# Householder rows spread over 64 partitions by DMA instead of by TensorE, in a four-block transformer kernel

## What was changed

The matmul and the copy go. In their place SP issues a transfer that reads row c of `AT`, from column c on, 64 times over and writes it to all 64 partitions of `BC`. ScalarE squares from `BC` in SBUF, and GpSimd and VectorE wait for the transfer too. In the model such a transfer lands 2.0 us later than its size alone says. And SP's transfers are now laid down as the steps of the other engines are, with a queue for each semaphore, by readiness.

```diff
-            name = "dma" if lane.name == "sp" else "table" if st.kind in TABLES else id(st.sem)
+            name = "table" if st.kind in TABLES else id(st.sem)
...
-            return wire.land(st.kb, at) if st.kb else at + (FILL if st.lane is pe else 0.0)
+            return (wire.land(st.kb, at) + (2.0 if st.kind == "hh_row" else 0.0)) if st.kb else at + (FILL if st.lane is pe else 0.0)
...
             for j in range(D):
-                yield from slot(rP)
-                _, c, pf = rP.take()
-                m = do(pe, "hh_mm", 0.1 + (C - j) * 0.0017, c=j, j=c, src=last, free=pf)
+                r = do(sp, "hh_row", 0.1, incs=16, c=j, src=last)
                 yield
-                a = do(act, "hh_row", 0.95, incs=2, c=j, j=c, src=m, free=last if j else None)
-                rP.free[c] = [a]
+                a = do(act, "hh_norm", 0.5, c=j, src=r)
                 yield
-                p = do(pool, "hh_root", 2.0, incs=5, c=j, src=a, half=hp, free=last if j else None)
+                p = do(pool, "hh_root", 2.0, incs=5, c=j, row=r, src=a, half=hp, free=last if j else None)
                 yield [p]
-                d = do(dve, "hh_step", 1.4, incs=4, c=j, src=a, root=p, at=p_in)
+                d = do(dve, "hh_step", 1.4, incs=4, c=j, row=r, src=a, root=p, at=p_in)
...
-            def hh_mm(st):
-                c = st["c"]
-                q.wait_ge(consts, st["src"], st["free"])
-                e.matmul(bank(st)[0:D, 0:C - c], IDF[0:D, c:c + 1].broadcast_to([D, D]), AT[:, c:C], start=True, stop=True).then_inc(st.sem)
...
-            def hh_row(st):
+            def hh_norm(st):
                 c = st["c"]
-                q.wait_ge(st["src"], st["free"])
-                e.activation(BC[:, c:C], bank(st)[0:D, 0:C - c], ACT.Copy).then_inc(st.sem)
-                e.activation(SQ[:, c:C], bank(st)[0:D, 0:C - c], ACT.Square, scale=2.0, accum_out=N2[:, 0:1]).then_inc(st.sem)
+                q.wait_ge(st["src"])
+                e.activation(SQ[:, c:C], BC[:, c:C], ACT.Square, scale=2.0, accum_out=N2[:, 0:1]).then_inc(st.sem)
...
+            def hh_row(st):
+                c = st["c"]
+                q.wait_ge(st["src"])
+                e.dma_start(BC[:, c:C], AT[c:c + 1, c:C].unsqueeze(1).broadcast_to([1, D, C - c])).then_inc(st.sem, 16)
```

More of the change, by code:

```diff
@@ L25 @@
 LAT, FILL, TAB = 0.08, 0.15, 1.3
-SIZES = dict(x_in=295, w_in=442, cond_in=345, w2_in=442, w_back=1400, w_keep=1400, g1_in=147, g2_in=295, tv_in=295, tv_out=295, out=295, v_in=640, wp1_in=350, p_in=74)
+SIZES = dict(x_in=295, w_in=442, cond_in=345, w2_in=442, w_back=1400, w_keep=1400, g1_in=147, g2_in=295, tv_in=295, tv_out=295, out=295, v_in=640, wp1_in=350, p_in=74, hh_row=37)
 AHEAD = 3
@@ L1668, in _ @@
             work = dict(cond_mm=cond_mm, cond_T=cond_T, xb_T=xb_T, qkv_mm=qkv_mm, tqk_T=tqk_T, t_top_mm=t_top_mm, t_top_T=t_top_T, t_s=t_s, t_av=t_av, t_bc=t_bc, t_proj=t_proj, qk_T=qk_T, top_mm=top_mm, top_T=top_T, s_mm=s_mm, av=av, o_T=o_T, proj_mm=proj_mm,
-                        gate_mm=gate_mm, up_mm=up_mm, down_mm=down_mm, pairs=pairs, hh_mm=hh_mm, v_T=v_T, v_gram=v_gram, n_T=n_T, n_sq=n_sq,
+                        gate_mm=gate_mm, up_mm=up_mm, down_mm=down_mm, pairs=pairs, v_T=v_T, v_gram=v_gram, n_T=n_T, n_sq=n_sq,
                         p_mm=p_mm, p_T=p_T, z_mm=z_mm, u_mm=u_mm, u_T=u_T, m_mm=m_mm, zr_mm=zr_mm, r_mm=r_mm)
@@ L1971, in hh_step @@
                 g, rt, w = (HS[:, k:k + 1] for k in range(3))
-                q.wait_ge(st["src"], st["at"], st["root"].at(4), (st.sem, st.first) if st.first else None)
+                q.wait_ge(st["src"], st["row"], st["at"], st["root"].at(4), (st.sem, st.first) if st.first else None)
                 e.tensor_tensor_reduce(out=HQ[:, j:C], in0=bc, in1=aj, scale=1.0, scalar=0.0, op0=ALU.mult, op1=ALU.add, accum_out=w).then_inc(st.sem)
@@ L2222, in _ @@
                         tv=tv, tq=tq, tk=tk, t_top_out=t_top_out, t_out=t_out, t_exp=t_exp, q_hi=q_hi, k_hi=k_hi, v=v, qt=qt, kt=kt, ot=ot, top_out=top_out, exps=exps, g_exp=g_exp, gelu=gelu,
-                        hh_row=hh_row, wu_hi=wu_hi, m_out=m_out, zr_out=zr_out)
+                        hh_norm=hh_norm, wu_hi=wu_hi, m_out=m_out, zr_out=zr_out)
             for st in act.steps:
@@ L2308, in hh_root @@
                 first, nb = BC[:, st["c"]:st["c"] + 1], NB[:, st["c"]:st["c"] + 1]
-                q.wait_ge(st["src"], st["half"], st["free"])
+                q.wait_ge(st["src"], st["row"], st["half"], st["free"])
                 e.tensor_scalar(N2[:, 2:3], first, 0.0, 0.5, ALU.is_ge, ALU.subtract).then_inc(st.sem)
@@ L2432, in out_ @@
                 e.dma_start(out_v[:, 2 * b:2 * b + 2, :], OUT[st["i"]]).then_inc(st.sem, 16)
-            work = dict(c_in=cin, x_in=x_in, p_in=pin, cond_in=cond_in, cond_out=cond_out, w_in=w_in, w2_in=w2_in, w_keep=w_keep, w_back=w_back, g1_in=g1_in,
+            work = dict(hh_row=hh_row, c_in=cin, x_in=x_in, p_in=pin, cond_in=cond_in, cond_out=cond_out, w_in=w_in, w2_in=w2_in, w_keep=w_keep, w_back=w_back, g1_in=g1_in,
                         g2_in=g2_in, top_row=top_row, wp1_in=wp1_in, tv_out=tv_out, tv_in=tv_in, t_row=t_row, v_in=v_in, u_dup=u_dup, out=out_)
```

## The program it belongs to

```python
U, _ = jnp.linalg.qr(P)                 # P: 288 x 64
R = _rotation(cond, W, b)               # expm of a skew 64 x 64 matrix per batch
z = jnp.einsum('btn,nd->btd', x, U)
z_rot = jnp.einsum('btd,bde->bte', z, R)
x_rot = x + jnp.einsum('btd,nd->btn', z_rot - z, U)
```

## The kernel as it stood

| | before |
|---|---|
| time of the runs, median (us) | 1424.22 |
| time of the profiled execution (us) | 1423.26 |
| its span in the trace (us) | 1421.4 |
| PE busy (us, share) | 1337.6, 94% |
| DVE, ACT, POOL busy (us) | 905.3, 790.5, 418.6 |
| mean granted TensorE clock | 0.982 |
| busy share of the 16 DMA engines, queue q1 | 21.7% |
| Householder matmuls, first and last start (us) | 36.9, 894.4 |
| last stage's output matmuls, first start (us) | 1230.8 |

### Profiler output for the unedited kernel

The page is one execution under the profiler, slowest core; times in us unless marked ns, Lnnn a source line. Parts: engine busy times, 40 slices in busy tenths (PEclk is TensorE's granted clock), DMA queues, the critical chain, the costliest instruction groups (busy, mean ns, idle before and its releaser), DMA issues.

```text
span 1421.4 us, 33456 instructions
## 1 busy us (share of the span) xinstructions
PE 1337.6 (94%) x13353; PEld 954.3 (67%) x13353; DVE 905.3 (64%) x2013; ACT 790.5 (56%) x1607; POOL 418.6 (29%) x805
## 2 busy tenths in 40 slices
PE   5778999999899999999999999989999999999997
PEld 3335666666576787767778677767766766676775
DVE  5787977577674654665447554566765876674743
ACT  3666667767563533454436443565566756665642
POOL 4122325253331212323333233221322323231220
PEclk9899999999999999999999999999999999999998
DMA  5233134344315111122121312232000120000000
GB/s 144 77 97 117 31 108 146 122 115 141 89 28 134 49 73 51 26 69 82 45 78 31 89 58 82 93 72 69 2 26 13 57 56 6 18 5 23 23 18 25
DMA packets 76815, 92.00 MB, mean 65 GB/s; under 512 B 39053, under 2 KB 69878, under 8 KB 73334
## 3 DMA queue, kind: packets, MB, share of 16 engines
q1 hardware_dynamic: 76390, 89.59, 21.7%
q10 hardware_dynamic: 272, 0.29, 0.1%
HBM read 73.22 MB, written 16.38 MB: 63 GB/s over the span
## 4 chain that ended last, share of the span: by engine, by line
PE 77%; DVE 8%; issue 4%; DMA 4%; ACT 4%; POOL 1%; SPq 1%; POOLq 0%; DVEq 0%; ACTq 0%
PE P L1580 19%; PE P L1427 12%; PE P L1590 7%; PE P L1592 7%; PE P L1591 7%; DVE NM L1853 4%; PE P L1556 4%; PE P L1547 2%; PE P L1607 2%; PE P L1454 2%; PE P L1523 2%; PE P L1444 2%; PE P L1532 1%; PE P L1601 1%; PE P L1587 1%
## 5 line engine op out<-in xcount | busy, mean ns | idle before, releaser
L1580 PE MATMUL P<-XT,W 128*128 128x256 f16 x3024 | 357.8, 274 | 5.9 <-DVE NM L1853 2.2
L1580 PEld LDWEIGHTS P<-XT,W 128*128 128x128 f16 x3024 | 290.0, 98 | 61.6 <-issue 15.6
L2294 POOL TENSOR_TENSOR X<-X,TM 128x288 f32<-128x288 f32 x144 | 123.0, 855 | 466.0 <-DVE TM L1928 339.4
L1590 PE MATMUL P<-W,H 128*128 128x288 f16 x864 | 248.1, 287 | 0.7 <-DVE H L1922 0.7
L1592 PE MATMUL P<-W,H 128*128 128x288 f16 x864 | 247.6, 287 | 0.0
L1591 PE MATMUL P<-W,H 128*128 128x288 f16 x864 | 247.6, 287 | 0.0
L2200 ACT ACTIVATE G<-P 128x512 f32<-128x512 f32 (+1 forms) x240 | 133.0, 554 | 167.3 <-PE P L1580 160.0
L2189 ACT ACTIVATE ARENA<-P 128x512 f32<-128x512 f32 x256 | 136.6, 599 | 77.8 <-PE P L1547 77.4
L2299 POOL TENSOR_TENSOR H<-G,H 128x512 f16<-128x512 f32 (+1 forms) x97 | 102.8, 1064 | 249.3 <-ACT H L2201 239.5
L1853 DVE TENSOR_REDUCE NM<-P 128x2 f16<-128x512 f32 x256 | 159.7, 686 | 19.5 <-PE P L1532 18.9
L1427 PE MATMUL P<-WQ,XT 128*128 128x288 f16 x1008 | 141.2, 289 | 5.5 <-issue 3.1
(11 more groups left out here) (307 smaller groups left out, 2181.8 us busy)
## 6 DMA issues: line engine op xcount, KB each, us to landing
W<-scr_w SPq DMA_DIRECT2D x9, 1440.0 KB, 6.3
W<-scr_w SPq DMA_DIRECT2D x9, 1368.0 KB, 5.7
scr_w<-W SPq DMA_DIRECT2D x4, 1440.0 KB, 6.1
scr_w<-W SPq DMA_DIRECT2D x4, 1368.0 KB, 5.8
STG<-in_L_w SPq DMA_DIRECT2D x8, 576.0 KB, 6.0
STG<-in_L_w SPq DMA_DIRECT2D x9, 432.0 KB, 6.1
STG<-in_L_WT SPq DMA_DIRECT2D x11, 324.0 KB, 4.4
G<-scr_ada SPq DMA_DIRECT2D x24, 144.0 KB, 3.3
```

The source lines that it names most:

```text
L1580: ins = e.matmul(bank(st)[:, 256 * k:256 * k + 256], W1[:, w, m * 128:(m + 1) * 128], XT[:, x, at:at + 256], start=i == 0, stop=i == 6)
L1590: e.matmul(o, hi, W2[:, 2 * m, :], start=False, stop=False)
L2294: e.tensor_tensor(X[:, t, :], X[:, t, :], TM[st["k"]][:, :], ALU.add).then_inc(st.sem)
```

## Expected

TensorE was taken to bound the kernel; 80% of the 41.35 us of removed matmuls, 33 us, and nothing for SP's new order, gave 1424.2 - 33 = 1391 us. Range: 1378 to 1408 us in 8 of 10 cases.

## Measured

The kernel now needs 2.6% less time.

The changed kernel took 1387.80 us (median of 4 runs, 1385.44 to 1389.93) beside 1424.44 us of the kernel before on the same chip: a ratio of 0.9742, 95% interval 0.9725 to 0.9759, 36.6 us less. The profiled execution has a span of 1386.1 us.

The account below looks back on a forecast made before the run.

Parts of the forecast that it names:

- TensorE's time passes to the end almost one for one: Whole kernel: TensorE, busy for 1337.6 of 1421.4 us, sets the length, so time removed there shortens the end about equally.
- 41.35 us of matmul records are removed, of which 80%, 33 us, come back: TensorE: 64 two-pass fp32 Householder matmuls go, a union of 41.35 us busy time; 33 us of it was counted as gain.
- the 20% taken off: TensorE: allowance from 41.35 to 33 us for holes left idle, overlapping modelled ends and small waits from the new order.
- The reasons given for the idle time: TensorE: some removed matmuls filled holes that will now be idle; part of the idle time ahead of them goes.
- part of the idle time ahead of them: TensorE before the Householder matmuls: 12.6 us idle for the DVE step and 12.6 us of issue, part expected to go.
- the new order of SP's transfers gives nothing: SP's queue: the new order of its transfers was counted as no gain in the sum.
- 1391 us: Whole kernel: the forecast time, 1424.2 us less 33 us.
- the longer Householder step is off the path that sets the end: Householder chain: slower by DMA, yet it ends before its first user, the last stage's matmuls at 1230.8 us.
- 3 us more per step: Householder chain: added time per row transfer, from a 144 KB transfer landing in 3.3 us; 13.6 us becomes 16.6 us.
- 1085 us at worst: Householder chain: its latest expected end, at 16.6 us per step.
- the way to a slower kernel: SP's in-order queue: waiting rows hold up other transfers, 51 us lost against 41 us saved, 1434 us; slower by over 0.2%: 0.09.
- The 0.8 us: TensorE, in the slower case: further wait at each of 64 steps because SP's queue is held up, 51 us in all.

## Review

### Why the prediction was right, and which step was mis-sized

**The main cause.** The Householder rows' fp32 matmuls, 64 of two passes each, sat in the stream of the engine that sets the kernel's length, busy for 94% of the span before and after. Taking them out, with the rest of the change, brought TensorE's busy time from 1337.6 to 1296.8 us and the kernel from 1424.4 to 1387.8 us. When a matmul of the same shape that nobody waits for was put back at each step of the changed kernel, it took 1424.4 us: 36.6 us more, with rows still going by DMA, no copy on ScalarE, and the new order of SP's transfers. That kernel has a plan of its own too, and plans alone move the time (below), but the account holds on TensorE itself: 36.0 us more busy time, idle time the same (89.1 and 89.3 us), 35.8 us more span. In a kernel whose order on every engine was left as it was, each matmul of before issued twice, 28.1 us more busy time made the span 21.2 us longer. That TensorE's time for these matmuls is the main cause is shown by the two together.

**What the equality hides.** That the matmuls put back cost just the measured gain is partly luck. Three things make up the 36.6 us: the new order of SP's transfers alone gave 12.1 us; rows by DMA with the matmuls kept (1424.4 us, beside 1413.4 us with the new order and matmuls but no row transfers) cost 11.0 us, all of it idle time on TensorE; and taking the matmuls out gave 36.6 us. Each of the first two is small enough to be the luck of one plan (below). They nearly cancel. The three add up to 37.7 us, and the kernel before took 1424.4 us beside the changed kernel and 1425.5 us beside the others.

**That TensorE's time passes to the end almost one for one: right in one run, three quarters in the other.** With the matmul put back, busy time rose by 36.0 us and the span by 35.8. With each matmul issued twice, 21.2 of 28.1 us reached the span.

**That 41.35 us of matmul records are removed, of which 80%, 33 us, come back: the sum was near (36.6 us), but this term was too large for the part it was meant for.** With rows by DMA and SP's transfers in the old order the kernel took 1398.6 us, 26.9 us less than the 1425.5 us of the kernel before, run beside it. Busy time fell by 37.3 us in that kernel; the 41.35 us of records overstate it, as a record overlaps the next matmul (0.68 us long, 0.61 us until the next one starts). And TensorE's idle time rose by 10.7 us, which the 20% taken off did not cover. The reasons given for the idle time did not hold either. It was to rise as the matmuls' places stay empty, but it is the same with the matmuls put back and without them (89.1 and 89.3 us). And part of the idle time ahead of them (12.6 us for VectorE, 12.6 us of issue) was to go, but idle time rose in all.

**That the new order of SP's transfers gives nothing: this step failed.** With that order alone, and matmuls and copies kept, the kernel took 1413.4 us, 12.1 us less than the 1425.5 us of the kernel before (ratio 0.9919, 0.9902 to 0.9935); on top of rows by DMA it gave 10.8 us. The two errors, 6 us too much for the rows and 12 us too little for the order, offset each other, and 1391 us came out 3 us from the measured time. That closeness was luck; the way of the change and its main cause were not.

**That the longer Householder step is off the path that sets the end: right.** A row takes 4.1 us to land, where 3 us more per step were estimated from a larger transfer. The 64 steps ended at 846 us, against 894 us before, and nearly 500 us ahead of the last stage's output matmuls. The bound given, 1085 us at worst, was no bound: with rows by DMA and SP's old order the last square started at 1220 us. Even there 127 us were left.

**That SP's queue is held up by rows that wait for VectorE, 0.8 us of TensorE's time at each step, 51 us in all (the way to a slower kernel): the wait is there, its price is not.** SP stood 273.8 us in 50 waits for the step before, but TensorE's idle time grew by 5.5 us in all, and by 11.7 us beside the kernel with matmuls and the new order. The 0.8 us had no measured row behind it.

**What stays open.** Rows by DMA raised TensorE's idle time by 11 to 12 us in three comparisons (under the old order, under the new one, and under the new one with the matmuls put back), and the new order of SP lowered it by 6 and 5 us. Changing only the assumed landing time of a row in the plan, from 2.0 to 1.0 us above its size, with the same work, cost 16.8 us (1404.6 us). That is as much as either effect, so I don't claim a mechanism for them: they may be the luck of one plan. Adding 64 idle row transfers to the kernel with matmuls and the new order of SP made it 26 us slower (1439.5 against 1413.4 us), with 14.4 us more idle and 13.8 us more busy time on TensorE, at a mean granted clock of 0.973 and not 0.986; how much of this is the transfers and how much the plan they changed was not separated.

### What to carry to other kernels

On the engine that sets the length, count what an instruction adds from its start to the next one's start, and not its record: 0.61 us and not 0.68 for these matmuls. A slower way (4.1 us for a row by DMA) on idle resources was a good trade for 0.6 us on that engine, as the slower chain had slack of its own; but it was not free, since the kernels with rows by DMA had some 11 us more idle time on TensorE. In a kernel whose order is made from a model of costs, each edit also draws a new plan, here worth up to 17 us; so size such effects with a run of each part, and put the measured landing time into the model.

### What the runs showed of the hardware

Moving 74 KB or less (64 copies of at most 1152 bytes) from one partition to 64 took 3.6 us at the least, 4.1 in the median, 6.8 at the most, over rows that shrink from 288 to 225 elements, in the changed kernel.

The second of two equal fp32 matmuls in a row added 0.47 us for 279 columns; the lone one took 0.61 us until the next matmul started. Why they differ was not tested. The weight load ahead of each pass is one candidate. The kernel before loads these 64x64 fp32 weights in 132 ns in the median; 128x128 weights take it 141 ns in fp32 and 98 ns in fp16:

```profile
L1607 PEld LDWEIGHTS P<-AT,IDF x128: 128/132/223, 36.8 to 894.2; 64*64 64x64 f32 x128
```

```profile
L1454 PEld LDWEIGHTS P<-IDF,ARENA x256: 137/141/231, 18.3 to 1388.2; 128*128 128x128 f32 x128
```

```profile
L1580 PEld LDWEIGHTS P<-XT,W x3024: 95/98/152, 139.3 to 1401.8; 128*128 128x128 f16 x189
```

By the Trainium skill ("TensorE: Matmul & The Clock Gate", section "Weight-path perf modes — Fast Weight Load (FWL) and DoubleRow") the fast weight load is on when the number of weights is 128 and the type isn't fp32. The trace is in line with that rule, with 98 ns against 141 ns for the same shape. That the load is what makes the lone matmul dearer is not shown.

TensorE's busy time is not a measure of work alone: with the same matmuls it was 1332.8 us in one kernel and 1346.6 us in another, at mean granted clocks of 0.986 and 0.973. The clock row of the latter's page shows slices at 0.7 to 0.8 early and at 0.8 again near the end; over the first 150 us the mean is 0.85, and 0.91 in the former kernel.
